# Messages with the attribute product in halves and a new order of work; seven row buffers in all sums over edges

**Profiler page.** One profiled execution on the slowest core, in us unless ns is written; L12 is line 12 of the kernel. 1 busy time (PEld: TensorE's weight loads), 2 busy tenths in 40 slices (PEclk: granted clock), 3 DMA queues, 4 the chain that ended last, 5 costly groups with the idle time before them and its releaser, 6 DMA issues. The chain is left out here.

```text
span 3981.8 us, 63386 instructions
## 1 busy us (share of the span) xinstructions
PE 3302.0 (83%) x15056; PEld 2413.9 (61%) x15056; DVE 2650.2 (67%) x5890; ACT 1301.4 (33%) x3035; POOL 2176.4 (55%) x2681
## 2 busy tenths in 40 slices
PE   6999999949999799999587996999202669976899
PEld 4888888825555577777334885888100137731677
DVE  5333333349999499999715997888114658843798
ACT  0111111128888566666342111222000112211232
POOL 1111111176666399998555774666684667745332
PEclk9999999969999899999798997999555879988999
DMA  3333333354444344444486764887102879978898
GB/s 116 115 117 117 114 117 117 110 157 142 140 140 134 117 139 147 138 147 138 151 279 222 218 217 155 259 259 242 37 6 63 268 239 314 310 236 253 268 299 265
DMA packets 380031, 699.33 MB, mean 176 GB/s; under 512 B 88890, under 2 KB 91497, under 8 KB 379818
## 3 DMA queue, kind: packets, MB, share of 16 engines
q1 hardware_dynamic: 313658, 506.57, 38.6%
q0 software_dynamic: 66288, 191.78, 16.5%
HBM read 403.31 MB, written 294.76 MB: 175 GB/s over the span
## 5 line engine op out<-in xcount | busy, mean ns | idle before, releaser
L242 PE MATMUL sort_p_out<-sort_w_lo,sort_xT_hi 128*128 128x512 f32 x948 | 371.4, 392 | 0.0
L242 PE MATMUL sort_p_out<-sort_w_hi,sort_xT_hi 128*128 128x512 f32 x948 | 371.0, 391 | 0.0
L436 DVE TENSOR_TENSOR sort_res<-sort_p_out,sort_bias 128x512 f32<-128x512 f32 x158 | 109.3, 692 | 391.1 <-PE sort_p_out L242 391.1
L539 POOL CAST sort_pos_i<-sort_rank 125x1 int32 (+1 forms) x80 | 16.9, 212 | 571.4 <-DVE sort_rank L425 514.6
L949 PE MATMUL sums_p_sum<-sums_msg,sums_same 128*128 128x512 f32 x316 | 206.7, 760 | 113.5 <-DVE sums_msg L929 43.0
L242 PE MATMUL sort_p_out<-sort_w_hi,sort_xT_lo 128*128 128x512 f32 x948 | 271.7, 408 | 0.0
L949 PEld LDWEIGHTS sums_p_sum<-sums_msg,sums_same 128*128 128x128 f32 x316 | 58.4, 222 | 261.0 <-issue 174.8
L242 PEld LDWEIGHTS sort_p_out<-sort_w_lo,sort_xT_hi 128*128 128x128 f32 x948 | 178.5, 188 | 40.6
L242 PEld LDWEIGHTS sort_p_out<-sort_w_hi,sort_xT_hi 128*128 128x128 f32 x948 | 178.3, 188 | 39.9
L924 DVE COPY sums_res<-sums_p_sum 128x512 f32<-128x512 f32 x158 | 108.7, 688 | 115.1 <-PE sums_p_sum L949 114.7
L242 PEld LDWEIGHTS sort_p_out<-sort_w_hi,sort_xT_lo 128*128 128x128 f32 x948 | 166.5, 189 | 26.4
(11 more groups left out here) (445 smaller groups left out, 10685.8 us busy)
## 6 DMA issues: line engine op xcount, KB each, us to landing
sums<-sums_res SPq DMA_DIRECT2D x237, 256.0 KB, 4.1
from_src<-sort_res SPq DMA_DIRECT2D x79, 256.0 KB, 2.0
from_dst<-sort_res SPq DMA_DIRECT2D x79, 256.0 KB, 2.6
from_x<-sort_res SPq DMA_DIRECT2D x79, 256.0 KB, 2.0
sums<-messages_res SPq DMA_DIRECT2D x79, 256.0 KB, 2.0
update_fx<-from_x SPq DMA_DIRECT2D x79, 256.0 KB, 2.6
x<-update_res SPq DMA_DIRECT2D x79, 256.0 KB, 3.8
conv_xt<-x SPq DMA_DIRECT2D x79, 256.0 KB, 2.8
```

Source lines behind the costliest of these rows:

```text
L242: ins = nc.tensor.matmul(out, x_half[:, i, :], w_half[:, j, :], start=n == 0, stop=n == len(products) - 1)
L436: nc.vector.tensor_tensor(res[n][s % 2][:, :], p_out[n][:, :], bias[n][:, :], ALU.add)\
```

**Starting point.**

| what | value |
|---|---|
| time, median of 3 runs | 3993.59 us (3993.0 to 3995.13) |
| profiled execution, its own time | 3983.55 us |
| its span | 3981.8 us |
| TensorE busy | 3302.0 us (83%) |
| VectorE busy | 2650.2 us (67%) |
| ScalarE busy | 1301.4 us (33%) |
| GpSimd busy | 2176.4 us (55%) |
| DMA moved | 699.33 MB, mean 176 GB/s |
| messages, first to last instruction of the loop | about 846 to 1329 us |
| sums1 / sums2 / sums3, the tiles | about 1957 to 2124 / 3060 to 3216 / 3518 to 3674 us |

**Computes.**

```python
x = _layernorm(x + _L0_gnn_ref(x, edge_index, edge_attr_64, ...))   # layer 0
x = _layernorm(x + _L1_gnn_ref(x, batch0, edge_index, ...))
x = _layernorm(x + _L2_gnn_ref(x, edge_index, ...))
x = _layernorm(x + _L3_gnn_ref(x, src, dst, ...))

# layer 0: the messages
edge_feat = concatenate([x[src], x[dst], edge_attr], axis=-1)
h = mish(edge_feat @ W1 + b1)
messages = mish(h @ W2 + b2)
agg = segment_sum(messages, dst)
# layer 1: agg = segment_sum(batchnorm(x)[edge_index[0]], edge_index[1])   (sums1)
# layer 2: segment_sum(alpha[:, None] * Wx[v_src], v_tgt) for each of 8 heads (sums2)
# layer 3: agg = segment_sum(x[src], dst)                                     (sums3)
```

**Patch.** In the messages the turned attributes are stored twice, one below the other: the upper 64 partitions are rounded to fp32r, the lower 64 hold what the rounding left (a VectorE subtraction). Two fp32r products, with the rounded W1 rows and with the rest of them, replace the float32 product. The attribute rows are loaded twice for it, and turned by a transpose. VectorE adds the two gathered parts one after the other; GpSimd no longer adds them, and spreads the `same` matrix instead of ScalarE. The order of the parts in each engine's loop, and some lags, are new. In `segment_sums` the gathers are unrolled and take their indices from the list itself, into seven row buffers; the small tiles keep four. The vector and tensor engines' loops are unrolled where they read those buffers. `sums1` has seven row buffers in place of six.

```diff
@@ -682,11 +682,12 @@
 
 
     with Stage(nc, "messages") as st:
-        w1 = st.sb("w1", [DE, D])
+        w1, w1_hi, w1_lo = st.sb("w1", [P, D]), st.sb("w1_hi", [P, D], F32R), st.sb("w1_lo", [DE, D], F32R)
+        w1_hi_made, w1_made, at_hi_made = st.sem("w1_hi_made"), st.sem("w1_made"), st.sem("at_hi_made")
         bias = st.sb("bias", [P, D])
         idx = [st.slots(st.sb, f"idx{n}_", 4, [P, 1], I32) for n in range(2)]
         part = [st.slots(st.sb, f"part{n}_", 4, [P, D]) for n in range(2)]
-        at_rows, at = st.slots(st.sb, "at_rows", 4, [P, DE]), st.slots(st.sb, "at", 2, [DE, P])
+        at_rows, at = st.slots(st.sb, "at_rows", 4, [P, 2, DE]), st.slots(st.sb, "at", 2, [P, P], F32R)
         at_in, at_turned = st.slots(st.sem, "at_in", 4), st.sem("at_turned")
         first, second = Mish(nc, st, "first", 4), Mish(nc, st, "second", 4)
         first.two = second.two = c["two"]
@@ -709,7 +710,8 @@
         with nc.Block() as block:
             @block.sync
             def _(sp):
-                sp.dma_start(w1[:, :], W1[2 * D:2 * D + DE, :]).then_inc(weights, 16)
+                for n in range(2):
+                    sp.dma_start(w1[n * DE:(n + 1) * DE, :], W1[2 * D:2 * D + DE, :]).then_inc(weights, 16)
                 sp.dma_start(bias[:, :], row_of_all(b2)).then_inc(weights, 16)
                 sp.wait_ge(zeroed, 1)
                 sp.dma_start(sums[ZROW:, :], zeros[:, :]).then_inc(zero_row, 16)
@@ -717,7 +719,8 @@
 
                 def load(t, s):
                     wait(sp, at_turned, t - 3)
-                    sp.dma_start(at_rows[s][:, :], sorted_edges[bass.ds(t * P, P), 2:]).then_inc(at_in[s], 16)
+                    for n in range(2):
+                        sp.dma_start(at_rows[s][:, n, :], sorted_edges[bass.ds(t * P, P), 2:]).then_inc(at_in[s], 16)
 
                 def store(t, s):
                     wait(sp, evacuated, t + 1)
@@ -751,30 +754,44 @@
                     pool.wait_ge(first.z_made, NET - 4)
                     gather(NET - 1, (NET - 1) % 4)
 
-                def add_parts(t, s):
-                    if isinstance(t, int) and t == NET - 3:
+                def spread_same(t, s):
+                    if isinstance(t, int) and t == NET - 9:
                         last_gather()
-                    for n in range(2):
-                        wait(pool, gathered[n][s], landed(t, s, 4))
-                    nc.gpsimd.tensor_tensor(part[0][s][:, :], part[0][s][:, :], part[1][s][:, :], ALU.add)\
-                        .then_inc(parts_added, 1)
-
-                over_tiles(pool, NET, 4, (0, stage_and_gather), (3, add_parts))
+                    wait(pool, summed, t - 1)
+                    nc.gpsimd.tensor_copy(same[s % 2][:, :],
+                                          c["same"][:, bass.ds(t, 1), :].rearrange("p o m -> p (o m)"))\
+                        .then_inc(same_made, 1)
+
+                over_tiles(pool, NET, 4, (0, stage_and_gather), (9, spread_same))
 
             @block.vector
             def _(dve):
-                dve.wait_ge(weights, 32)
+                dve.wait_ge(weights, 48)
+                nc.vector.tensor_copy(w1_hi[:, :], w1[:, :]).then_inc(w1_hi_made, 1)
+                dve.wait_ge(w1_hi_made, 1)
+                nc.vector.tensor_tensor(w1_lo[:, :], w1[0:DE, :], w1_hi[0:DE, :], ALU.subtract).then_inc(w1_made, 1)
+
+                def rest_of_attr(t, s):
+                    wait(dve, at_hi_made, t + 1)
+                    nc.vector.tensor_tensor(at[s % 2][DE:P, :], p_z[s % 2][DE:P, 0:P], at[s % 2][DE:P, :],
+                                            ALU.subtract).then_inc(at_made, 1)
 
...
 
-                def first_z(t, s):
+                def add_source(t, s):
                     wait(dve, z_product, t + 1)
-                    wait(dve, parts_added, t + 1)
+                    wait(dve, gathered[0][s], landed(t, s, 4))
                     wait(dve, first.made, t - 3)
                     nc.vector.tensor_tensor(first.z[s][:, :], p_z[s % 2][:, :], part[0][s][:, :], ALU.add)\
+                        .then_inc(parts_added, 1)
+
+                def add_destination(t, s):
+                    wait(dve, parts_added, t + 1)
+                    wait(dve, gathered[1][s], landed(t, s, 4))
+                    nc.vector.tensor_tensor(first.z[s][:, :], first.z[s][:, :], part[1][s][:, :], ALU.add)\
                         .then_inc(first.z_made, 1)
 
                 def second_z(t, s):
@@ -791,9 +808,9 @@
                     wait(dve, summed, t - 1)
                     second.finish(dve, msg[s % 2][:, :], t, s)
 
-                over_tiles(dve, NET, 4, (5, lambda t, s: first.product(dve, t, s)),
-                           (9, lambda t, s: second.product(dve, t, s)), (6, finish_first), (10, finish_second),
-                           (4, first_z), (8, second_z), (6, rest_of_h))
+                over_tiles(dve, NET, 4, (6, finish_first), (10, finish_second),
+                           (5, lambda t, s: first.product(dve, t, s)), (9, lambda t, s: second.product(dve, t, s)),
+                           (3, rest_of_attr), (6, rest_of_h), (4, add_source), (8, second_z), (4, add_destination))
 
             @block.scalar
             def _(act):
@@ -811,32 +828,27 @@
                 def copy_attr(t, s):
                     wait(act, at_turned, t + 1)
                     wait(act, z_product, t - 1)
-                    nc.scalar.copy(at[s % 2][:, :], p_z[s % 2][0:DE, 0:P]).then_inc(at_made, 1)
-
-                def spread_same(t, s):
-                    wait(act, summed, t - 1)
-                    nc.scalar.copy(same[s % 2][:, :], c["same"][:, bass.ds(t, 1), :].rearrange("p o m -> p (o m)"))\
-                        .then_inc(same_made, 1)
-
-                over_tiles(act, NET, 4, (3, copy_attr),
+                    nc.scalar.copy(at[s % 2][:, :], p_z[s % 2][:, 0:P]).then_inc(at_hi_made, 1)
+
+                over_tiles(act, NET, 4, (9, lambda t, s: second.exp(act, t, s)), (5, lambda t, s: first.exp(act, t, s)),
+                           (3, copy_attr), (12, evacuate), (6, copy_turned),
                            (5, lambda t, s: first.log(act, t, s)), (9, lambda t, s: second.log(act, t, s)),
-                           (5, lambda t, s: first.inverse(act, t, s)), (9, lambda t, s: second.inverse(act, t, s)),
-                           (9, spread_same), (6, copy_turned), (12, evacuate),
-                           (4, lambda t, s: first.exp(act, t, s)), (8, lambda t, s: second.exp(act, t, s)))
+                           (5, lambda t, s: first.inverse(act, t, s)), (9, lambda t, s: second.inverse(act, t, s)))
 
             @block.tensor
             def _(pe):
-                pe.wait_ge(weights, 32)
+                pe.wait_ge(w1_made, 1)
 
                 def turn_attr(t, s):
-                    wait(pe, at_in[s], landed(t, s, 4))
+                    wait(pe, at_in[s], 2 * landed(t, s, 4))
                     wait(pe, first.z_made, t - 1)
-                    nc.tensor.matmul(p_z[s % 2][0:DE, 0:P], at_rows[s][:, :], c["ident"][:, :],
-                                     start=True, stop=True).then_inc(at_turned, 1)
+                    nc.tensor.transpose(p_z[s % 2][:, 0:P], at_rows[s][:, :, :].rearrange("p n d -> p (n d)"),
+                                        c["ident"][:, :]).then_inc(at_turned, 1)
 
                 def attr_product(t, s):
                     wait(pe, at_made, t + 1)
-                    nc.tensor.matmul(p_z[s % 2][:, :], at[s % 2][:, :], w1[:, :], start=True, stop=True)\
+                    nc.tensor.matmul(p_z[s % 2][:, :], at[s % 2][:, :], w1_hi[:, :], start=True, stop=False)
+                    nc.tensor.matmul(p_z[s % 2][:, :], at[s % 2][0:DE, :], w1_lo[:, :], start=False, stop=True)\
                         .then_inc(z_product, 1)
 
                 def turn(t, s):
@@ -860,7 +872,7 @@
                     nc.tensor.matmul(p_sum[s % 2][:, :], same[s % 2][:, :], msg[s % 2][:, :], start=True, stop=True)\
                         .then_inc(summed, 1)
 
-                over_tiles(pe, NET, 4, (3, turn_attr), (11, add_up), (3, attr_product), (6, turn), (7, multiply))
+                over_tiles(pe, NET, 4, (4, attr_product), (11, add_up), (3, turn_attr), (6, turn), (7, multiply))
     join_tiles(nc, c, "messages_join", sums)
 
 
@@ -869,87 +881,68 @@
 
 
     with Stage(nc, name) as st:
-        U = 4
-        idx = st.slots(st.sb, "idx", U, [P, 1], I32)
-        msg = st.slots(st.sb, "msg", U, [P, D])
-        same = st.slots(st.sb, "same", U, [P, P])
-        res = st.slots(st.sb, "res", U, [P, D])
-        p_sum = st.slots(st.ps, "p_sum", U)
+        U, R = 7, 4
+        dest = st.slots(st.sb, "rows", U, [P, D])
+        same, res = st.slots(st.sb, "same", R, [P, P]), st.slots(st.sb, "res", R, [P, D])
+        p_sum = st.slots(st.ps, "p_sum", R)
         zeros = st.sb("zeros", [P, D])
-        staged, same_made, summed = st.sem("staged"), st.sem("same_made"), st.sem("summed")
```

(84 more changed lines are left out.)

**After the run.** Change in run time: -2.9%.

| | before | after |
|---|---|---|
| time, median of 4 runs | 3994.36 us | 3877.41 us (3875.57 to 3883.02) |
| ratio, 95% interval | | 0.971 (0.9693 to 0.9726) |
| profiled execution, its span | 3983.55, 3981.8 us | 3877.47, 3875.8 us |
| messages, first load of attributes to the load of the tails | 483.0 us | 436.8 us |
| first sum, first evacuation to the next stage's first load | 169.7 us | 169.3 us |

The kernel became 117 us faster by the medians. The two profiled executions differ by 106 us (the one of before was 11 us under its median), and the stages account for that: 46.2 from the messages, 32.5 and 36.5 from the last two sums, less 9.2 given back in all else, in pieces of at most three microseconds in stages that did not change (the first sum, counted there, gained 0.4). An evacuation is the copy of a finished sum from PSUM to SBUF.

A forecast was written before the change was run, and what follows sets the result against it. The prediction took VectorE, held up by GpSimd's addition, to bound the messages, and gathers in flight the last two sums. Gains of 12 (messages), 50 (those sums) and 3 us (first sum) make 65, so 3928 us, range 3890 to 3955.

The forecast's parts named there:

- The last two sums: Two sums after the scores: some three gathers in flight limit them; seven buffers with direct indices gain 50 us for both.
- Messages, the limit: Messages: VectorE, held up while GpSimd adds, sets the tile time; dropping that addition takes 5.8 us to about 5.6.
- it gave back more: Messages, TensorE: the attribute product, twice 672 ns before, goes as two passes of halves; TensorE gives back more than VectorE.
- Messages, the size: Messages over 79 tiles: 12 us gained, up to 25 if GpSimd's copy holds up nothing.
- A full operation: Messages, VectorE: one more full operation per tile, priced at 0.68 us.
- The hold-up: Messages, VectorE: the second finish is held up 1.4 us per tile while GpSimd adds; the change removes this.
- The subtraction: Messages, VectorE: a new half-size subtraction per tile costs about 0.25 us, an estimate.
- hold-up by GpSimd's copy of the selection matrix: Messages, VectorE: GpSimd's copy of the selection matrix perhaps holds it up 0.2 to 0.3 us.
- The prediction's own terms: Messages, VectorE per tile: 1.4 us goes and about 1.2 comes, over 79 tiles.
- way to the other side: Messages: new order makes VectorE and ScalarE wait, 1 us per tile; sums' DMA stays 269 GB/s; about 4073 us; slower 0.04.
- the ceiling: Last two sums: the DMA fills at the first sum's 329 GB/s, share 0.95, so 1.6 us per 0.524 MB tile.
- allowance for imperfect filling: Last two sums: 27 us each, less some for imperfect filling, gives 50 us for both.

**Why the prediction was wrong.**

**The gain was under-forecast: 65 us forecast, 117 measured, 106 between the profiled executions.** The direction was right. The time, 3877 us, lies under the stated range of 3890 to 3955.

**Main cause of the outcome.** The last two sums had kept too few gathers in flight; with more row buffers and no copied indices they moved 330 GB/s where they had moved about 263, and took 32.5 and 36.5 us less. The messages took 46.2 us less because both engines that were full got less work per tile: TensorE's fell from 5.81 us to about 5.0 (the 5.01 that it took with nothing else in its way, in a run in which GpSimd adds again), VectorE's from about 5.8 (six operations at 0.60, the held-up one at 2.09 and 0.12 of small waits) to 5.25, and 5.25 is what a tile takes now.

**Messages, the limit: wrong.** GpSimd's addition held up an operation of VectorE by 1.4 us per tile. The prediction took that for time on the path and worked out the new time from VectorE alone; of TensorE it said only that it gave back more, and put no time to it. In the kernel before, TensorE had no slack either. With the addition moved to VectorE and nothing else changed, VectorE's busy time from 900 to 1240 us fell from 335.75 us to 291.49, TensorE's stayed at 340.00, and the kernel took 3997.3 us against 3995.4. The prediction's own row had TensorE busy 418.98 of 420 us beside VectorE's 412.88. What TensorE gave back was the condition of any gain.

**Messages, the size: 12 us forecast, 46 measured.** Of the 46.2 us, read in the messages of four profiles, the new order with the old parts brings 3.4 (483.0 to 479.6). Everything else but the halves brings 30.8 more (448.8, the run with the float32 product put back alone, 3889.3 us), and the halves 12.0 (436.8).

- TensorE gave up two pieces. Turning the attributes by a transpose instead of a float32 product took about 0.40 us off a tile (5.82 to 5.42, the change of neighbours included); the prediction had no term for it. The halves took up to 0.41 more (5.42 to 5.01), of which VectorE's 5.25 lets only a part show.
- VectorE's account was mis-priced on both sides. A full operation was priced at its duration, 0.68 us, and costs 0.60 from start to start. The hold-up was priced at 1.4 and costs 1.49 (2.09 to the next start instead of 0.60). The subtraction, priced at 0.25, costs 0.33. The 0.2 to 0.3 us of hold-up by GpSimd's copy of the selection matrix are shown by no run: no full operation of VectorE lasts over 692 ns on average in the kernel after. So 1.49 goes and 0.93 comes, 0.56 us less: 5.81 becomes 5.25, as measured. The prediction's own terms (1.4 less 1.2 us, 79 times) make 16 us and not the 12 that it stated, and without the hold-up by the copy 37 and not 25.
- 0.56 us times 72 is 40 of the 46 us; the other 6 lie at the ends of the stage.

**The order: right that it could hurt, silent on what it was for.** The prediction's way to the other side was that the new order would make the engines wait for each other. The opposite held: the new parts in the old order took 3962.6 us, 85 more, and 6.24 us per tile. The attributes' longer way (TensorE, ScalarE, VectorE, TensorE) then had to fit in one turn of TensorE's loop, and VectorE waited for ScalarE's copy before the operation that TensorE waited for. The order alone, with the old parts, brought 3 us in the messages. By itself neither the new parts nor the new order shortened the messages by more than that.

**The last two sums: mechanism right, size under.** The prediction said that three gathers in flight set the pace and that the DMA would be the next limit: 50 us. It came to 69.0. The term that was too small is the ceiling: it took 329 GB/s at a share of 0.95, seen in a stage that has other work, as the most there is; inside the second sum the changed kernel moved 356 at a share of 1.00. Some 8 us more went in the prediction's own sum: 1.97 less 1.6 us is 0.37 and not 0.35, twice 79 times 0.37 is 58, and its allowance for imperfect filling took that to 50. The index copies were not the cost: with them kept and eight slots given (eight row buffers, and eight result buffers too), the kernel took 3865.6 us, faster still, at up to 397 GB/s. With direct indices but four row buffers it took 3910.2.

**The first sum: 3 us forecast, 0.4 measured.** A seventh row buffer shortened GpSimd's waits for a buffer from 63.0 to 41.7 us and moved no end. ScalarE, which evacuates there, still waits for the product (47.7 us) and for stores (39.0); that these hold the stage is argued from the waits.

What stays open: why TensorE's selection product (1.06 to 0.96 us) and turning of h (0.41 to 0.36) let the next one start sooner beside a transpose; what makes the pipeline change its rhythm when GpSimd adds in the new order; and what the transpose alone, without halves and without the moved additions, would have brought.

**What to carry to other kernels.**

When two engines are both over 98% busy, price both, and let the new time be the larger of the two. A single edit that relieves one of them can be worth nothing, even if it takes away a visible hold-up. Take the price of an operation in a full queue from start to start, not from its duration. For gathers, count how many can be in flight before blaming the work of the engine that issues them. A DMA share near 1.00 does not prove the ceiling: the third sum moved 354 GB/s at 1.01 and, with more buffers, 397 at 1.03.

**What the runs showed of the hardware.**

- GpSimd's addition of two 128x512 tiles (1.27 to 1.30 us) held up a VectorE operation with both inputs in SBUF (1.81 us and 2.16 us instead of 0.69) and not one with an input in PSUM (0.68 and 0.69). In the kernel after, GpSimd pays instead: its copies of 128 indices take 0.49 and 0.66 us where they took 0.18 and 0.17, beside VectorE operations with both inputs in SBUF, which keep their 0.69.
- With the addition back on GpSimd and the new order, one execution changed between two rhythms inside the messages (5.01 us per tile, then 5.87, after about 1120 us), with no change in its instructions. In the first the addition falls beside operations with an input in PSUM, in the second beside one with both in SBUF.
- With eight slots, gathers and stores together reached 374 and 397 GB/s over 80 us each, on the one core that this kernel uses. The page "DMA: Bandwidth & Descriptors" of the Trainium skill, section "Specifications", gives about 358 GB/s as the limit of HBM for a core, the half of a stack's bandwidth; here reads and writes together went past it, and the measurement decides.
- TensorE turned 64 columns of attributes by a float32 product in 0.36 us and 128 columns by a transpose in 0.11, from start to start, where TensorE set the pace. (In the kernel after it is 0.23 and more, as what follows waits for VectorE.)
- Full VectorE operations (128x512, float32) in a full queue start every 0.60 us, while each is recorded with 0.68 to 0.69.
